# The last head of the first pair goes from its relu into the projection's input by DMA, with norm 1 of that pair two steps forward

## The diff under test

The relu of pair 0's last head no longer goes to `relu_d` and back. Two DMAs copy it into `proj_raw`, which is the buffer of `y[1]`. The first three heads of pair 0 are loaded into the same buffer a turn earlier, and GpSimd splits the first half (heads 0 and 1) there. The second half (heads 2 and 3) is split by ScalarE (high part) and VectorE (low part) at step `LN0 - 1`. `LN0` is two steps lower, and with it the projection and norm 1 of pair 0. The residual of pair 1 is loaded into `y[1]` after the split instead of in turn 0.

```diff
@@ -101,7 +101,7 @@
 CONV_STEPS, POOL_STEPS = DVE_TAPS + 2, 2 * POOL_TAPS - 1 + ACT_TAPS
 
 
-LN0 = UNITS - 8
+LN0 = UNITS - 10
 LN0_PROJ, LN0_STATS, LN0_SQUARE = (LN0, LN0 + 1), (LN0 + 3, LN0 + 5, LN0 + 7), LN0 + 4
 LN0_VEC = {LN0 + 1: ("add0",), LN0 + 2: ("add1", 0), LN0 + 3: (1, 2), LN0 + 4: (3,), LN0 + 5: (4,), LN0 + 6: (5,),
            LN0 + 7: (6, 7), LN0 + 8: (8,), LN0 + 9: (9, 10), LN0 + 10: (11, 12)}
@@ -220,6 +220,8 @@
         proj_in = [sb(f"proj_in{b}", [P, KT, 2, N], F32R) for b in range(2)]
         proj_hi = sb("proj_hi", [P, KT, 2, N], F32R)
         y = [sb(f"y{b}", [P, KT * TM]) for b in range(2)]
+
+        proj_raw = y[1][:, :].rearrange("p (a b n) -> p a b n", a=KT, b=2)
         z = [sb(f"z{b}", [P, KT * TM]) for b in range(2)]
         z_hi, z_lo = ([sb(f"{n}{b}", [P, KT * TM], F32R) for b in range(2)] for n in ("z_hi", "z_lo"))
 
@@ -260,6 +262,7 @@
         s_xa = [sem(f"x_loaded{g}") for g in range(GROUPS)]
         s_xr = [sem(f"residual_loaded{b}") for b in range(2)]
         s_pin = [sem(f"proj_input_loaded{b}") for b in range(2)]
+        s_first, s_early = sem("first_last_head_loaded"), sem("first_heads_loaded")
         s_qst, s_kst, s_out = sem("q_stacked"), sem("k_blocked"), sem("out_stored")
         s_rf = [sem(f"relu_stored{b}") for b in range(2)]
         s_rl = [sem(f"last_relu_stored{p}") for p in range(NPAIRS)]
@@ -273,6 +276,7 @@
         a_g, a_sq1, a_sq2 = sem("gelu_done"), sem("norm1_squares"), sem("norm2_squares")
         v_s, v_rs, v_n, v_f = sem("scores_read"), sem("sums_inverted"), sem("attended_scaled"), sem("feat_ready")
         v_conv, v_qs, v_ks = sem("conv_steps"), sem("q_split"), sem("k_stacked")
+        a_pj, g_pj = sem("first_proj_hi"), sem("first_proj_split")
         v_pj, v_y = sem("proj_input_split"), sem("y_ready")
         v_l1, v_l2 = sem("norm1_steps"), sem("norm2_steps")
         g_conv, g_hl = sem("conv_pool_steps"), sem("h_lo_done")
@@ -347,6 +351,19 @@
                 for h in range(2):
                     sp.dma_start(relu_d[p, 64 * (i % 2):64 * (i % 2) + 64, i // 2, h, :],
                                  relu[t.t % 2][64 * h:64 * h + 64, j, :]).then_inc(s_rl[p], 16)
+
+            def first_heads():
+
+                for n in range(2):
+                    await_(s_rf[n], 32 * ((TURNS - 2 * GROUPS - n) // 2 + 1))
+                sp.dma_start(proj_raw[:, 0, :, :], relu_d[0, :, 0, :, :]).then_inc(s_early, 16)
+                sp.dma_start(proj_raw[0:64, 1, :, :], relu_d[0, 0:64, 1, :, :]).then_inc(s_first, 16)
+
+            def first_last_head():
+                t = ALL_TURNS[TURNS - GROUPS]
+                await_(a_r, t.pairs0 + 1)
+                for h in range(2):
+                    sp.dma_start(proj_raw[64:P, 1, h, :], relu[t.t % 2][64 * h:64 * h + 64, 0, :]).then_inc(s_first, 16)
 
             def store_relu(t):
 
@@ -393,12 +410,10 @@
             for n in range(PER_TURN):
                 load_piece(n)
             for t in ALL_TURNS:
+                if t.t == TURNS - 2:
+                    first_heads()
                 if t.t == TURNS - 1:
-
-                    for n in range(2):
-                        await_(s_rf[n], 32 * ((TURNS - GROUPS + 1 - n) // 2))
-                    store_last(0)
-                    load_proj(0)
+                    first_last_head()
                     store_last(1)
                 block_k(t)
                 stack_q(t)
@@ -412,10 +427,12 @@
                     load_piece(n)
                 if t.t == 0:
                     residual(0)
-                    residual(1)
 
             store_last(2)
             load_proj(1)
+            await_(g_pj, 2)
+            await_(v_pj, 1)
+            residual(1)
             for p in range(GROUP, NPAIRS):
                 store_last(p)
             for c in range(NPAIRS + 1):
@@ -526,7 +543,9 @@
             def proj(p, *parts):
                 rows, cols, _ = KINDS[KIND_OF[p]]
                 T = tokens(p)
-                pe.wait_ge(v_pj, p * 2 + 2)
+                if p == 0:
+                    pe.wait_ge(g_pj, 2)
+                pe.wait_ge(v_pj, p * 2 + 1)
                 if p == 1:
 
                     pe.wait_ge(a_r, TURNS * GROUP)
@@ -725,7 +744,11 @@
                 act.wait_ge(p_b, pair + 1)
                 if t.t - 2 >= TURNS - GROUPS:
 
-                    act.wait_ge(s_rl[GROUP * (t.t - 2 - (TURNS - GROUPS)) + p], 32)
+                    last = GROUP * (t.t - 2 - (TURNS - GROUPS)) + p
+                    if last == 0:
+                        act.wait_ge(s_first, 48)
+                    else:
+                        act.wait_ge(s_rl[last], 32)
                 elif p == 0 and t.t > 1:
 
                     act.wait_ge(s_rf[t.t % 2], t.t // 2 * 32)
@@ -733,6 +756,10 @@
 
                     act.wait_ge(v_f, pair + 1)
                 act.activation(relu[t.t % 2][:, p, :], mix[pair % 2][:, 0:N], ACT.Relu, bias=col("bv", t.head)).then_inc(a_r, 1)
+
+            def first_proj_hi():
+                act.wait_ge(s_first, 48)
+                act.activation(proj_hi[:, 1, :, :], proj_raw[:, 1, :, :], ACT.Copy).then_inc(a_pj, 1)
 
             def square(p, which):
                 steps, src, done, at = (v_l1, y[p % 2], a_sq1, 4) if which == 1 else (v_l2, r, a_sq2, 6)
@@ -770,6 +797,8 @@
                 b, p = pair_of(s)
                 if b:
                     relu_pair(b, p)
+                if s == LN0 - 1:
+                    first_proj_hi()
                 if s == LN0_SQUARE:
                     square(0, 1)
 
@@ -893,14 +922,19 @@
                 x, hi = (a[:, :, :, :].rearrange("p a b n -> p (a b n)") for a in (proj_in[p % 2], proj_hi))
                 for n in numbers:
                     if n == 0:
-                        dve.wait_ge(s_pin[p % 2], 16 * (p // 2 + 1))
+                        dve.wait_ge(s_pin[p % 2], 16 * ((p + 1) // 2))
                         if p > 0:
 
                             dve.wait_ge(p_proj, p * KT)
                         dve.tensor_copy(hi, x.bitcast(F32)).then_inc(v_pj, 1)
                     else:
-                        dve.wait_ge(v_pj, p * 2 + 1)
+                        dve.wait_ge(v_pj, p * 2)
                         dve.tensor_tensor(x, x.bitcast(F32), hi.bitcast(F32), ALU.subtract).then_inc(v_pj, 1)
+
+            def first_proj_lo():
+                dve.wait_ge(a_pj, 1)
+                dve.tensor_tensor(proj_in[0][:, 1, :, :], proj_raw[:, 1, :, :], proj_hi[:, 1, :, :].bitcast(F32),
+                                  ALU.subtract).then_inc(v_pj, 1)
 
             def add_proj(p, *parts):
                 T = tokens(p)
@@ -989,6 +1023,8 @@
                 b, p = pair_of(s)
                 if b and not b.last:
                     next_feat(b, p)
+                if s == LN0 - 1:
+                    first_proj_lo()
                 for part in LN0_VEC.get(s, ()):
                     if part == "add0":
 
@@ -1056,11 +1092,12 @@
                 pool.tensor_tensor(lo, src, hi.bitcast(F32), ALU.subtract).then_inc(g_split, 1)
 
             def first_proj_split():
-                x, hi = (a[:, :, :, :].rearrange("p a b n -> p (a b n)") for a in (proj_in[0], proj_hi))
-                pool.wait_ge(s_pin[0], 16)
-                pool.tensor_scalar(hi, x.bitcast(F32), 1.0, 0.0, ALU.mult, ALU.add).then_inc(v_pj, 1)
-                pool.wait_ge(v_pj, 1)
-                pool.tensor_tensor(x, x.bitcast(F32), hi.bitcast(F32), ALU.subtract).then_inc(v_pj, 1)
+
+                pool.wait_ge(s_early, 16)
+                pool.tensor_scalar(proj_hi[:, 0, :, :], proj_raw[:, 0, :, :], 1.0, 0.0, ALU.mult, ALU.add).then_inc(g_pj, 1)
+                pool.wait_ge(g_pj, 1)
+                pool.tensor_tensor(proj_in[0][:, 0, :, :], proj_raw[:, 0, :, :], proj_hi[:, 0, :, :].bitcast(F32),
+                                   ALU.subtract).then_inc(g_pj, 1)
 
             def rsqrt(p, which):
                 steps, done, at = (v_l1, g_p1, 6) if which == 1 else (v_l2, g_p2, 8)
@@ -1075,7 +1112,7 @@
 
             for t in ALL_TURNS:
                 conv_taps(t)
-                if t.t == TURNS - 1:
+                if t.t == TURNS - 2:
                     first_proj_split()
                 for n in range(PER_TURN * t.t, min(PER_TURN * (t.t + 1), len(pieces))):
                     split_piece(n)
```

## What the kernel has to compute

```python
# per window of 14x14 tokens; 9 windows in an image of 40x40
feat = chunks[0]
for i in range(NH):                       # 4 heads, each on top of the one before
    if i > 0:
        feat = feat + chunks[i]
    qkv = _conv1x1(feat, Wqkv[i], bqkv[i])
    q, k, v = jnp.split(qkv, [KEY_DIM, 2 * KEY_DIM], axis=1)
    q = depthwise_5x5(q, Wdw[i]) + bdw[i]
    attn = softmax(jnp.einsum('bcn,bcm->bnm', q, k) * SCALE + bias[i])
    feat = jnp.einsum('bdm,bnm->bdn', v, attn).reshape(Bw, D, H, W)
    feats.append(feat)
src2 = _conv1x1(jax.nn.relu(jnp.concatenate(feats, axis=1)), Wproj, bproj)
...
x = _layernorm_cf(src + src2, norm1_w, norm1_b)     # "norm 1"
h = _conv1x1(gelu(_conv1x1(x, Wfc1, bfc1)), Wfc2, bfc2)   # 256 -> 2048 -> 256 channels
return _layernorm_cf(x + h, norm2_w, norm2_b)       # "norm 2"
```

## The kernel as it stood

| what | value |
|---|---|
| median of 3 runs | 536.57 us (535.96 to 574.42) |
| the profiled execution's own time | 538.83 us |
| its span on the slowest core (core 3) | 537.0 us |
| spans of the 8 cores | 529.8 to 537.0 us |
| busy: TensorE / VectorE / ScalarE / GpSimd | 90% / 63% / 58% / 57% |
| share of fc1 (L597) in the chain that ended last | 27% |
| share of fc2 (L610) in that chain | 26% |
| share of the projection (L548) in that chain | 3% |

### Its profile

The page is one execution under the profiler, slowest core; times in us unless marked ns, Lnnn a source line. Parts: engine busy times, 40 slices in busy tenths (PEclk is TensorE's granted clock), DMA queues, the critical chain, the costliest instruction groups (busy, mean ns, idle before and its releaser), DMA issues.

```text
span 537.0 us, 10118 instructions; the slowest of 8 cores (529.8 to 537.0 us)
## 1 busy us (share of the span) xinstructions
PE 482.9 (90%) x3324; PEld 463.1 (86%) x3324; DVE 338.1 (63%) x921; ACT 313.5 (58%) x693; POOL 305.9 (57%) x408
## 2 busy tenths in 40 slices
PE   5479888888878889999999999999999999999991
PEld 3368777787778879999999999999999999999991
DVE  7588999999889783154464464455673755734333
ACT  3378889899779765543544543554545545455540
POOL 4986888887544413554654654654646546455541
PEclk9579999999899998999999999999999999999996
DMA  8452444443322413000020020020020200000000
GB/s 210 119 164 67 117 124 121 119 130 97 82 69 70 135 27 102 1 31 2 1 87 1 0 87 1 1 87 1 12 76 1 78 2 1 26 2 27 1 26 22
DMA packets 21204, 31.24 MB, mean 58 GB/s; under 512 B 2622, under 2 KB 11966, under 8 KB 21152
## 3 DMA queue, kind: packets, MB, share of 16 engines
q1 hardware_dynamic: 21152, 30.60, 20.2%
HBM read 16.48 MB, written 6.89 MB: 44 GB/s over the span
## 4 chain that ended last, share of the span: by engine, by line
PE 66%; DVE 18%; DMA 4%; issue 4%; ACT 3%; POOL 3%; SPq 1%; DVEq 0%; POOLq 0%; ACTq 0%
PE bank L597 27%; PE bank L610 26%; DVE conv L824 5%; DVE nscore L866 4%; PE bank L548 3%; PE bank L447 2%; PE bank L574 2%; DMA q_stack<-q_lo 2%; DVE x_in L890 1%; PE bank L485 1%; PE bank L577 1%; ACT prob L712 1%; DVE k_all L851 1%; DVE attended L880 1%; DMA wq<-in_wqkv 1%
## 5 line engine op out<-in xcount | busy, mean ns | idle before, releaser
L1095 POOL TENSOR_TENSOR k_room<-x_in,h_hi 128x392 fp32r<-128x392 f32 (+2 forms) x144 | 148.2, 1029 | 147.3 <-ACT x_in L753 143.6
L750 ACT ACTIVATE h_hi<-bank,vecs 128x392 fp32r<-128x392 f32 (+2 forms) x144 | 80.6, 560 | 161.4 <-PE bank L597 161.2
L597 PE MATMUL bank<-z_hi,w1h 128*128 128x392 f32 (+2 forms) x288 | 95.8, 333 | 1.2 <-DVE z_lo L972 1.1
L597 PE MATMUL bank<-z_lo,w1h 128*128 128x392 f32 (+2 forms) x288 | 94.0, 326 | 0.0
L597 PE MATMUL bank<-z_hi,w1l 128*128 128x392 f32 (+2 forms) x288 | 93.9, 326 | 0.0
L610 PE MATMUL bank<-h_hi,w2h 128*128 128x392 f32 (+2 forms) x288 | 93.6, 325 | 0.0
L610 PE MATMUL bank<-k_room,w2h 128*128 128x392 f32 (+2 forms) x288 | 93.5, 325 | 0.0
L610 PE MATMUL bank<-h_hi,w2l 128*128 128x392 f32 (+2 forms) x288 | 93.4, 324 | 0.0
L753 ACT ACTIVATE x_in<-bank,vecs 128x392 f32<-128x392 f32 (+2 forms) x144 | 79.6, 552 | 0.0
L515 PE MATMUL bank<-vt,probt 98*98 98x98 f32 x576 | 63.0, 253 | 0.0
L712 ACT ACTIVATE prob<-nscore,nmax 98x196 f32<-98x196 f32 x144 | 58.2, 455 | 3.8 <-DVE nmax L866 2.8
(11 more groups left out here) (109 smaller groups left out, 879.8 us busy)
## 6 DMA issues: line engine op xcount, KB each, us to landing
x_in<-in_xa SPq DMA_DIRECT2D x12, 294.0 KB, 4.6
k_room<-k_all SPq DMA_DIRECT2D x24, 147.0 KB, 2.5
proj_in<-relu_d SPq DMA_DIRECT2D x9, 392.0 KB, 3.6
relu_d<-relu SPq DMA_DIRECT2D x18, 147.0 KB, 2.9
q_stack<-q_hi SPq DMA_DIRECT2D x24, 98.0 KB, 2.0
y<-in_xr SPq DMA_DIRECT2D x4, 392.0 KB, 5.9
out<-r SPq DMA_DIRECT2D x4, 392.0 KB, 2.7
y<-in_xr SPq DMA_DIRECT2D x4, 336.0 KB, 3.4
```

The source lines that it names most:

```text
L597: mm = pe.matmul(hid[f % 2][:, 0:T], w[:, k, f * P:(f + 1) * P], x[:, k, :], start=n == 0, stop=n == 3 * KT - 1)
L750: act.activation(h_hi[:, b % HRING, 0:T], hid[f % 2][:, 0:T], ACT.Gelu, bias=col("b1", f)).then_inc(a_g, 1)
L1095: pool.tensor_tensor(h_lo[:, b % HRING, 0:T], h_f[b % 3][:, 0:T], h_hi[:, b % HRING, 0:T].bitcast(F32), ALU.subtract).then_inc(g_hl, 1)
```

## Forecast, written ahead of the run

TensorE bounds the second half; the change shortens a chain of waits before it. Scores 1.5 us later, tail -2.8 us, fc1's clock some -0.4 us: 1.7 us faster in all, 534.8 us, 8 times in 10 between 532.4 and 537.4 us.

## On the chip

The kernel now needs 0.54% more time.

The changed kernel took 539.24 us against 536.09 us before (medians of 12 runs each). The ratio is 1.0054, with a 95% interval of 1.0040 to 1.0068; it leaves out one run of each kernel of over 574 us, in which some cores ran at a lower granted clock. So the change makes the kernel about 2.9 us slower.

The account below looks back on a forecast made before the run.

Parts of the forecast that it names:

- The stand of VectorE: Ahead of the last q split: VectorE stands 1.7 us and works 0.6 us more, shifting everything behind by about 2.3 us.
- What the stand does to TensorE's clock: Behind VectorE's stand: everything shifts by about 2.3 us, and TensorE's two projection halves take 2.3 us together.
- The early projection halves, less the waits that go: Last score steps: projection halves add 2.3 us; the split wait (-2.0 us) and the half in step 65 (-1.1 us) go.
- The credit of 2.0 us for the wait for GpSimd's split: Scores of step 65: the wait for the split, from about 182.3 to 184.3 us, goes, saving 2.0 us.
- The tail: Last scores to fc1's first product: falls from 8.0 to about 5.2 us, with z_lo two steps sooner; -2.8 us.
- fc1's start at the low clock: Start of fc1: its first products run less long at the low clock, saving some 0.4 us.
- The strongest way to the other side: VectorE's stand before the last q split passed on whole, early norm steps slowing the score loop by their saving: 538 us.

## Review

### Why the prediction was wrong

The prediction was 534.8 us, some 1.7 us faster than before, and at most 537.4 us; the kernel took 539.24 us, 0.54% (0.40 to 0.68%) slower than before. The main cause of the measured outcome is that VectorE, ahead of reading the next scores, stands 1.54 us for ScalarE's high part and then subtracts for 0.86 us, which leaves TensorE idle for 2.5 us, and that TensorE's clock is down to half behind this idle time. With VectorE's subtraction one step later and nothing else changed, the kernel took 533.2 us, 0.9941 of the time before.

Step by step, where the stretch is the time from the last q product to the last scores of the attention (25.7 us before, 30.0 us in the changed kernel, means of the 8 cores):

- **The stand of VectorE** was foreseen at 1.7 us and its new work at 0.6 us, 2.3 us in all. Measured: 1.54 and 0.86 us, 2.40 us, and 2.5 us on TensorE. This step held. The subtraction took 0.86 us where it ran beside GpSimd's last adds, and 0.56 us in a kernel where GpSimd was idle by then. The Trainium skill, SBUF — State Buffer, section SBUF: two separate sides, says that a VectorE instruction with two SBUF inputs and a GpSimd instruction that reads SBUF take turns at a shared pair of ports; the longer duration beside GpSimd agrees with it.
- **What the stand does to TensorE's clock** is the step that failed. The prediction had it that "everything behind shifts by about 2.3 us" and priced the projection halves at full clock, 2.3 us together. But an idle time of 2.5 us was followed by a granted clock of 0.50, for 5.6 us on the core profiled, so that on that core the first projection half took 2.1 us instead of 1.2 us and the matmuls around it ran slower as well. With 11 useless matmuls in the idle time, the clock stayed at 1.00, the stretch fell from 30.0 to 28.0 us, and the kernel took 0.9995 of the time before instead of 1.0054. So the clock, which had no term in the sum, cost 2.0 us in the trace. In the same text the clock had a term at fc1's start; it was asked for only where it would bring something.
- **The early projection halves, less the waits that go** came to 2.3 - 2.0 - 1.1 = -0.8 us. With VectorE's subtraction one step later and so no stand, the stretch is 25.5 us against 25.7 us before, -0.2 us. The credit of 2.0 us for the wait for GpSimd's split was too high. Of it, 1.2 us was the projection half behind the wait and 0.8 us idle time of TensorE on the core that it was read from; on the 8 cores that idle time was 0.3 to 1.2 us. And not all of it could be had: with the new transfer, the projection at its old steps and no stand, the stretch shrank by 0.4 us only, as TensorE then waited 0.32 us behind the projection for the DMA of the last turn's q. Two steps earlier the second projection half runs while that DMA is under way, which fits that the early halves cost so little there; no run tests it by itself.
- **The tail** was put at 8.0 - 2.8 = 5.2 us from the last scores to fc1, and measured 6.2 us. The direction was right, the size off by 1.0 us: the norm step of 0.96 us now stands on VectorE between the last scores and their reading, which starts 0.87 us after their end instead of 0.22 us as before; where the other 0.35 us went was not traced.
- **fc1's start at the low clock** was given 0.4 us. From fc1's start to the last fc2 the mean of the cores fell from 319.4 to 319.1 us. The number held by luck, as it came of two effects of which one was not foreseen. Before, five cores took 320.0 us at a granted clock of 0.50 for fc1's first products and three took 318.5 us; in the change the clock stays up and all take 319.1 us. So five cores gained 0.9 us and three lost 0.6 us, which is the new wait of TensorE early in fc1 (0.73 us) while ScalarE loads its table for gelu.

The sum with the measured terms is -0.2 + 2.5 + 2.0 - 1.8 - 0.3 = +2.2 us, at the lower edge of what was measured (2.1 to 3.6 us). The strongest way to the other side, at 538 us, was that the stand is passed on whole and that the early norm steps slow the score loop. The first half is what happened, but the predicted sum already held it with its 2.3 us, and the second did not: with the norm steps as early and no stand, the stretch is 0.2 us shorter than before. The clock stood in neither.

About 0.7 us lie between this sum and the measured 2.9 us. The execution of the changed kernel that was profiled was itself shorter than the others: the mean span of its 8 cores was 534.0 us at a mean granted clock of 0.974, against 534.8 us at 0.971 in the ten other executions. That is enough to cover the gap, and a clock that stays low longer or on more cores would fit it; how it fell in those executions was not seen, so this stays open.

### What to carry to other kernels

When a producer and a consumer on two engines are written into the same step, look at where each stands within that step: the consumer (VectorE) came here after its taps, the producer (ScalarE) after its relu, and the 1.5 us between them went to the whole pipeline. A step's distance made the same change 1.1% faster. And a stand that reaches TensorE has two prices, the idle time and the clock behind it; where a gap like the ones here (1.8 and 2.5 us) appears in its timeline, compare the spacing of the same matmuls before and after it. Before crediting a wait that goes, find what would have ended the wait next. And before moving work to an earlier start, find what other engines used to do while it was awaited; here ScalarE's table load came out into the open.

### What the runs showed of the hardware that had not been expected

- One idle time of 2.5 us on TensorE, after dense work and with dense work behind it, was followed by half clock on all 8 cores; one of 1.79 us did the same on 2 of 8. Before the change, two of 0.83 and 1.10 us close together at the end of the attention were followed by half clock on 5 of 8. The loss by the clock (2.0 us) was nearly as large as the idle time.
- 22 recorded matmul passes whose results nobody reads, in that same idle time, were worth 0.6% of the kernel's time (1.0054 to 0.9995).
- The same subtraction of 128 x 392 elements took 0.86 us while GpSimd was adding and 0.56 us when it was not.
- ScalarE's table load of 1.28 us ahead of the first gelu made TensorE wait 0.73 us once fc1 began 1.8 us sooner behind the last scores.
